# DLRM tower: the last tile's pair products on column tiles of 32 in parts of 48 and 80 samples, and a single vector as a tile's last group

**Trace summary.** How to read it: one execution, slowest core, us unless ns; L and a number is a source line. 1 busy time by engine, 2 the same in 40 slices (tenths; PEclk the granted TensorE clock), 3 DMA queues, 4 the chain that set the end, 5 groups by cost and what they waited for, 6 DMA issues and landing times.

```text
span 116.6 us, 3542 instructions
## 1 busy us (share of the span) xinstructions
PE 103.4 (89%) x1436; PEld 85.5 (73%) x1436; DVE 75.6 (65%) x203; ACT 73.4 (63%) x182; POOL 72.4 (62%) x80
## 2 busy tenths in 40 slices
PE   4498999999988969599999999699996998996992
PEld 4154768778666659399978898589885986996990
DVE  3399999999999999999970176801489112487011
ACT  5983079998855735999937079953499614386111
POOL 3777777777777777867777777777777760000000
PEclk9999999999999999999999999999999999999999
DMA  2999989693476999322202212112222110000000
GB/s 67 287 250 235 240 200 243 149 236 83 109 210 158 216 227 237 79 51 60 56 24 63 55 45 68 51 49 63 55 55 65 48 45 23 6 8 0 0 0 1
DMA packets 6078, 12.00 MB, mean 103 GB/s; under 512 B 2525, under 2 KB 3041, under 8 KB 6046
## 3 DMA queue, kind: packets, MB, share of 16 engines
q1 hardware_dynamic: 3772, 7.10, 24.8%
q0 software_dynamic: 2272, 4.66, 16.4%
q10 hardware_dynamic: 18, 0.02, 0.1%
HBM read 11.62 MB, written 0.00 MB: 100 GB/s over the span
## 4 chain that ended last, share of the span: by engine, by line
DVE 44%; PE 34%; issue 12%; ACT 3%; POOL 2%; DMA 2%; ACTq 1%; DVEq 0%
DVE one_hot L545 30%; PE mlp L743 14%; DVE pairs L391 5%; PE gram L713 5%; DVE hot_part L554 4%; PE gram L705 3%; PE tp L654 3%; DVE pairs L386 2%; POOL emb L336 2%; DMA emb<-in_tbl,ids_sb 2%; ACT w_pair L471 2%; PE gram L685 2%; PE mlp L758 2%; PE tp L758 2%; PE gram L758 2%
## 5 line engine op out<-in xcount | busy, mean ns | idle before, releaser
L336 POOL DMA_INDIRECT emb<-in_tbl,ids_sb x71 | 71.4, 1006 | 22.5 <-issue 21.0
L685 PE MATMUL gram<-one_hot,hot_part 125*128 125x512 f32 (+1 forms) x152 | 38.8, 408 | 0.8 <-DVE hot_part L554 0.8
L545 DVE TENSOR_SCALAR one_hot<-hot_rel 125x512 fp32r<-125x512 f16 (+1 forms) x76 | 34.3, 451 | 4.1 <-ACT hot_rel L403 1.8
L685 PEld LDWEIGHTS gram<-one_hot,hot_part 125*128 125x128 f32 x152 | 28.9, 200 | 8.4 <-DVE hot_part L554 1.9
L431 ACT COPY vecT<-tp 128x384 f32<-128x384 f32 (+3 forms) x29 | 20.3, 787 | 1.5 <-PE tp L654 1.3
L743 PE MATMUL mlp<-pairs,w_pair 128*128 128x128 f32 x160 | 19.1, 276 | 1.9 <-DVE pairs L391 1.9
L743 PEld LDWEIGHTS mlp<-pairs,w_pair 128*128 128x128 f32 x160 | 18.3, 192 | 2.3 <-issue 2.2
L415 ACT CAST hot_part<-hot_tab 125x1024 fp32r<-125x1024 f32 (+2 forms) x9 | 9.4, 1049 | 11.7 <-PE gram L685 7.9
L391 ACT COPY pairs<-gram 27x80 f32<-27x80 f32 x68 | 14.7, 216 | 0.9
L391 DVE COPY pairs<-gram 27x80 f32<-27x80 f32 x60 | 14.5, 241 | 0.9
L713 PE MATMUL gram<-vecT 128*32 128x26 f32 x768 | 11.1, 194 | 3.0 <-issue 1.3
(11 more groups left out here) (49 smaller groups left out, 67.4 us busy)
## 6 DMA issues: line engine op xcount, KB each, us to landing
hot_tab<-in_tbl SPq DMA_DIRECT2D x7, 448.0 KB
emb<-in_tbl,ids_sb POOLq DMA_INDIRECT x71, 3.1
hot_tab<-in_tbl SPq DMA_DIRECT2D x2, 560.0 KB
w_dense<-in_W_top SPq DMA_DIRECT2D x2, 256.0 KB
w<-in_W_top SPq DMA_DIRECT2D x1, 512.0 KB
hot_tab<-in_tbl SPq DMA_DIRECT2D x7, 52.0 KB
dense<-in_r_dense_features SPq DMA_DIRECT2D x1, 256.0 KB, 7.9
hot_tab<-in_tbl SPq DMA_DIRECT2D x2, 65.0 KB
```

Of the source, the lines that this page charges most:

```text
L336: nc.gpsimd.indirect_dma_start(emb[:, t % 2, COLD.index(f), :], None, tables[f], bass.IndirectOffsetOnAxis(ids_sb[:, t, f:f + 1], 0)).then ...
L545: nc.vector.tensor_scalar(one_hot_of(k, c), hot_rel[:, k % RELS, 0:wide(k)], float(c), None, ALU.is_equal).then_inc(one_hot_set, 1)
L685: last = nc.tensor.matmul(hot_psum(k), hot_part[:, k % 2, part, c, :], one_hot_of(k, c), start=(part, c) == steps[0], stop=(part, c) == st ...
```

**Old kernel.**

| what | value |
|---|---|
| time, median of 3 runs (lowest, highest) | 118.72 us (118.66, 120.17) |
| profiled execution: its own time | 118.85 us |
| profiled execution: its span | 116.6 us |
| TensorE matmul (PE) busy | 103.4 us, 89% |
| VectorE (DVE) busy | 75.6 us, 65% |
| ScalarE (ACT) busy | 73.4 us, 63% |
| GpSimd (POOL) busy | 72.4 us, 62% |
| chain that ended last, by engine | DVE 44%, PE 34%, issue 12% |

**Reference program.**

```python
e = stack([tbl_f[ids[:, f]] for f in range(26)], axis=1)      # (512, 26, 128)
sd = einsum('bfd,bd->bf', e, dense)                           # 26 products with the dense vector
ss = einsum('bfd,bgd->bfg', e, e)                             # all pairs of features
pairs = ss[:, iu, ju]                                         # upper triangle, 325 pairs
h = concatenate([dense, sd, pairs, dense], axis=1)
h = maximum(h @ W_top1 + b_top1, 0)                           # 512 wide
h = maximum(h @ W_top2 + b_top2, 0)                           # 256 wide
y = h @ W_top3
```

**Patch.** The last tile's products were made two samples at a time on column tiles of 64 (128x64 weights against 52 columns), in two parts of 64 samples, with the dense part of layer 1 between the two. They are now made one sample at a time on column tiles of 32 (128x32 against 26 columns), as in the other tiles, in a part of 48 samples and a part of 80, which lies in two banks, and the dense part of layer 1 comes behind both. The number of idle matmuls ahead of the last layer 1 falls from 9 to 7. The group of vectors 4, 5 and 6 becomes a group of 4 and 5 and a group of 6 alone, in every tile, so each tile has one group more to turn and to copy. In the last tile the group of 6 is turned behind `layer3(2)`.

```diff
+    PARTS = [[(0, GPB), (GPB, GPT)]] * (NT - 1) + [[(0, 12), (12, GPT)]]
-    BUSY = 9
+    BUSY = 7
-    SLOTS = [[21, 22, 23, DENSE], [17, 18, 19, 20], [12, 13, 15, 16], [8, 9, 10], [4, 5, 6], [0, 1, 2]]
+    SLOTS = [[21, 22, 23, DENSE], [17, 18, 19, 20], [12, 13, 15, 16], [8, 9, 10], [4, 5], [6], [0, 1, 2]]
-    AFTER = [[0], [1], [2], [3], [4, 5], []]
+    AFTER = [[0], [1], [2], [3, 4], [5, 6], []]
...
             def grams(t, g):
...
-                if t == NT - 1:
-                    for i in range(GPB):
-                        for half in range(2):
-                            b = samples(t, g, 2 * half).start + 2 * i
-                            two = slice(b, b + 2)
-                            last = nc.tensor.matmul(two_banks[g][P // 2 * half:P // 2 * (half + 1), i, 0:2 * F],
-                                                    vecT[:, two, :].rearrange("p b s -> p (b s)"),
-                                                    vecT[:, two, 0:F], start=True, stop=True)
-                    last.then_inc(gram_done, 1)
-                    return
-                for i in range(GPB):
+                first, end = PARTS[t][g]
+                for i in range(end - first):
                     for s in range(SPG):
                         b = samples(t, g, s).start + i
-                        last = nc.tensor.matmul(gram[BANK_OF[t][g]][QUAD * s:QUAD * (s + 1), i, 0:F],
+                        last = nc.tensor.matmul(IN_BANKS[t][g][QUAD * s:QUAD * (s + 1), i, 0:F],
                                                 vecT[:, b, :], vecT[:, b, 0:F], start=True, stop=True)
                 last.then_inc(gram_done, 1)
...
             transposes(1, 3)
             transposes(1, 4)
+            transposes(1, 5)
             layer1_pairs(0, 1)
...
             transposes(2, 3)
             transposes(2, 4)
+            transposes(2, 5)
             layer1_pairs(1, 1)
...
             transposes(3, 4)
             layer3(2)
+            transposes(3, 5)

             grams(3, 0)
+            grams(3, 1)
             layer1_dense(3)
-            grams(3, 1)
             busy(BUSY, tp[0][:, 0])
```

More of the change, by code:

```diff
@@ L58, in dlrm_tower @@
     BANKS = 4
-    BANK_OF = [[0, 1], [2, 3], [0, 1]]
     NR = QUAD - NV
@@ L89, in dlrm_tower @@
     PAUSE = 1
+    PARTS = [[(0, GPB), (GPB, GPT)]] * (NT - 1) + [[(0, 12), (12, GPT)]]
     ON_SCALAR = [[range(3), range(2)]] + [[range(2), range(2)]] * (NT - 1)
     ON_SCALAR_BY = [len(s) for of_tile in ON_SCALAR for s in of_tile]
-    BUSY = 9
+    PARTS_BY = [sum(len(of_tile) for of_tile in PARTS[:t]) for t in range(NT + 1)]
+    BUSY = 7
     ONES_BY = [sum(HCS[:k]) for k in range(NH + 1)]
@@ L108, in dlrm_tower @@
     GROUPS_BY = [sum(GROUPS[:t]) for t in range(NT + 1)]
-    LONE_GROUP = [5, 3, 3, 3]
+    LONE_GROUP = [6, 3, 3, 3]
     assert all(len(slots_of(t, q)) < 4 for t, q in enumerate(LONE_GROUP)) and set(LONE) <= set(SLOTS[0] + SLOTS[1])
-    AFTER = [[0], [1], [2], [3], [4, 5], []]
+    AFTER = [[0], [1], [2], [3, 4], [5, 6], []]
     assert len(AFTER) == NF and sum(AFTER, []) == list(range(GROUPS[0]))
@@ L192, in dlrm_tower @@
         gram = [grams_all[:, i] for i in range(BANKS)]
-        two_banks = [grams_all[:, 2 * g:2 * g + 2].rearrange("p b g x -> p (b g x)")
-                     .rearrange("p (g x) -> p g x", x=2 * PITCH) for g in range(NG)]
+        in_two = [grams_all[:, i:i + 2].rearrange("p b g x -> p (b g) x") for i in (0, 2)]
+        IN_BANKS = [[gram[0], gram[1]], [gram[2], gram[3]], [gram[0], gram[1]], [gram[2], in_two[0]]]
         mlp = [ps(f"mlp{i}", [P, 4, P]) for i in range(2)]
@@ L356, in free_bank @@
         def free_bank(t, g):
-            return gram[BANK_OF[t][g]].rearrange("p g x -> p (g x)")
+            return gram[2 * (t % 2) + g].rearrange("p g x -> p (g x)")
         def h2_psum(t, n):
@@ L369, in lone_psum, with block_of, samples, copy_extra @@
             return tp[(GROUPS_BY[t] + LONE_GROUP[t]) % 2][0:1, 3]
-        def block_of(t, g, s, rows):
-            if t == NT - 1:
[L374 to L383, removed]
-            chunks = NC if j == 0 else NX - NC
[L386 to L392, removed]
+        def block_of(t, part, s, rows):
+            first, end = PARTS[t][part]
+            return IN_BANKS[t][part][QUAD * s:QUAD * s + rows, 0:end - first, 0:F]
+        def samples(t, part, s):
+            first, end = PARTS[t][part]
+            at = t * P + s * GPT
+            return slice(at + first, at + end)
+        def copy_extra(copy, t, part, s, j):
+            chunks = NC if j == 0 else NX - NC
+            return copy(pairs[QUAD * j:QUAD * (j + 1), 0:chunks, samples(t, part, s)],
+                        block_of(t, part, s, QUAD)[:, :, NK + NC * j:NK + NC * j + chunks].rearrange("p g c -> p c g"))
+        def copy_columns(copy, t, part, s, j):
+            return copy(pairs[QUAD * j:QUAD * j + NV, :, samples(t, part, s)],
+                        block_of(t, part, s, NV)[:, :, j:NK:SPG].rearrange("p g c -> p c g"))
         @block.scalar
@@ L440, in pairs_out @@
             def pairs_out(t, g):
-                act.wait_ge(gram_done, t * NG + g + 1)
+                act.wait_ge(gram_done, PARTS_BY[t] + g + 1)
                 for s in ON_SCALAR[t][g]:
@@ L446, in pairs_out @@
                     if j == 1:
-                        act.wait_ge(extra_act, 2 * sum(ON_SCALAR_BY[:t * NG + g + 1]))
+                        act.wait_ge(extra_act, 2 * sum(ON_SCALAR_BY[:PARTS_BY[t] + g + 1]))
                     for s in ON_SCALAR[t][g]:
@@ L496, in _ @@
             slots_out(1, 4)
+            slots_out(1, 5)
             pairs_out(1, 0)
@@ L505, in _ @@
             slots_out(2, 4)
+            slots_out(2, 5)
             pairs_out(2, 0)
@@ L514, in _ @@
             slots_out(3, 4)
-            for g in range(NG):
-                pairs_out(3, g)
+            slots_out(3, 5)
+            pairs_out(3, 0)
+            pairs_out(3, 1)
             h1_out(3)
@@ L571, in pairs_out @@
             def pairs_out(t, g):
-                dve.wait_ge(gram_done, t * NG + g + 1)
+                dve.wait_ge(gram_done, PARTS_BY[t] + g + 1)
                 for s in range(len(ON_SCALAR[t][g]), SPG):
@@ L577, in pairs_out @@
                     if j == 1:
-                        dve.wait_ge(extra_dve, 2 * sum(SPG - n for n in ON_SCALAR_BY[:t * NG + g + 1]))
+                        dve.wait_ge(extra_dve, 2 * sum(SPG - n for n in ON_SCALAR_BY[:PARTS_BY[t] + g + 1]))
                     for s in range(len(ON_SCALAR[t][g]), SPG):
@@ L690, in grams @@
             def grams(t, g):
-                k = t * NG + g
                 pe.wait_ge(vec_set, GROUPS_BY[t + 1])
@@ L694, in grams @@
                 if t >= 2:
-                    copied = NG * t if t == NT - 1 else NG * (t - 2) + g + 1
+                    copied = PARTS_BY[t] if t == NT - 1 else PARTS_BY[t - 2] + g + 1
                     pe.wait_ge(pairs_act, copied)
@@ L738, in layer1_pairs @@
                 pe.wait_ge(lone_in[t], 16)
-                pe.wait_ge(pairs_act, NG * (t + 1))
-                pe.wait_ge(pairs_dve, NG * (t + 1))
+                pe.wait_ge(pairs_act, PARTS_BY[t + 1])
+                pe.wait_ge(pairs_dve, PARTS_BY[t + 1])
                 for n in (2 * half, 2 * half + 1):
```

**Forecast.** From the last tile's products on, one chain of products, VectorE's copies and layers was taken to bound the kernel; -0.7 (earlier first part) + 0.8 (last-tile group) + 1.1 (hold-ups in tiles 1 and 2) = +1.2 us, 119.9 us, range 118.3 to 120.9.

**After the run.** The edit cost 4.3% of the run time.

The kernel after the change took 124.61 us (median of 4 runs, 123.97 to 125.86) against 119.03 us for the kernel before on the same chip (4 runs, 118.66 to 120.17). The ratio is 1.0434, 95% interval 1.0326 to 1.0542: slower, by 5.6 us between the medians. The highest run after, 125.86 us, was in a slower state and is left out of the ratio, which compares the means 124.39 and 119.22 us. The profiled execution took 124.98 us, with a span of 122.9 us; that of before took 118.85 us with a span of 116.6 us.

A forecast was written before the change was run, and what follows sets the result against it.

The forecast's parts named there:

- The first part is ready in 1.45 instead of 2.08 us, a gain of 0.7 with the wait that goes.: Last tile: 48 samples ready in about 1.45 us against 2.08 for 64, and VectorE's 0.1 us wait goes: -0.7 us.
- VectorE copy both parts without a pause: Last tile: VectorE's copies of both parts run without a pause, some 6.0 us, a sum that stays.
- The pace at which 64 samples had run in earlier tiles: Last tile's first part: 32-column products of earlier tiles, 1.9 to 2.0 us for 64 samples, set the 1.45 us for 48.
- In the last tile the extra group costs 0.8 us.: Last tile: the group turned behind layer 3 of the tile before, then copied, makes the first product about 0.8 us later.
- The single vector holds TensorE up by 0.8 and 0.7 us in tiles 1 and 2, and 0.4 of it is absorbed.: Tiles 1 and 2: turning waits for the copy of the group two before; 1.5 us together, 1.1 comes through.
- the slack of 0.4 us: Tile 2: copies end at 89.93, layer 1 starts at 90.39 because gathers were late, so 0.4 us of hold-up is absorbed.

**Why the prediction was wrong.**

The time was forecast as 119.9 us, between 118.3 and 120.9; it was 124.61 us. The direction held, the size did not.

**The main cause.** The loss of 4.3% is the sum of two parts, each measured alone. The extra group of vectors costs 2.3 to 3.1% (121.98 us against 118.75 us with it alone, the lower figure without the highest of the four runs): TensorE must wait for ScalarE at the single vector in tiles 1 and 2 and starts the last tile's products later. The new products cost 1.6% (120.6 us against 118.75 us with them alone): TensorE's instructions are not there in time, it pauses for 2.2 to 2.6 us, and VectorE, which the last tile hangs on, waits with it. In the profiled executions 4.5 us of the lag of 6.3 us stand ahead of the last tile's products, the rest behind their start.

**"The first part is ready in 1.45 instead of 2.08 us, a gain of 0.7 with the wait that goes."** This step failed: instead of a gain of 0.7 us the stretch from the first product to layer 1 grew by 1.58 us, from 8.34 to 9.92 us. The first part was in fact quicker than forecast: VectorE began to copy 1.07 us after the first product, against 2.12 us before, so 1.05 us were gained. But the forecast had VectorE copy both parts without a pause and gave no reason why the second part would be there in time. The pace at which 64 samples had run in earlier tiles, 1.8 to 2.1 us for 256 instructions, was taken from stretches with slow work on both sides; in the last tile 512 instructions follow each other. After 256 of them in 1.28 us TensorE stood still for 2.45 us, and VectorE waited 2.36 us. That the pause belongs to the instruction stream is shown: 64 instructions added at the very start moved it by 32 matmul records, from after 246 to after 214 of 256. With half of the products left out, so half of the instructions, and the same copies, there was no pause, and the last tile took 7.11 us from its first product to layer 1 instead of 9.92 us. That the stream waits for new instructions rests on the packets of 16.4 KB on the DMA queue named `instruction`: with the whole change TensorE went on 2.6 us after such a packet began at 102.9 us, and again 2.6 us after one began at 106.6 us (1.37 us for the packet itself and 1.3 us more). Why no packet began earlier is not shown. The kernel before had a pause of this kind as well, 1.28 us in the products of tile 0, which ended 3.0 us after a packet on this queue began; the forecast passed over it. The Trainium skill (Runtime: NRT & Kernel Launch, Instruction fetch mechanics) says that instructions are refilled in blocks of 16 KiB, which are 256 instructions, and that the crossing from one block to the next is mostly hidden. The block agrees with the trace, 128 matmul and 128 weight-load records between the pauses; that it is hidden does not hold here, where 256 instructions ran in 1.28 us and the pause after them was 2.45 us.

**A term that was missing: the clock.** Behind the pause the granted clock was 0.50 for 3.4 us. The idle matmuls then took 0.22 us a record instead of 0.13 us and ended later than VectorE's copies, at 113.5 us, so they became the last thing that layer 1 waited for: it began 0.55 us after VectorE's last copy instead of 0.14 us. The other 0.21 us of the step of +0.62 us is VectorE's larger second part. Layer 1 took 4.98 instead of 4.70 us. The idle matmuls, which are there to keep the clock up, ran too late to do it and held up the path themselves.

**"In the last tile the extra group costs 0.8 us."** This was right: the step from layer 1 of tile 2 to the first product grew by 0.87 us, both in the whole change and with the extra group alone. With the group in the last tile only, this step grew by 0.87 us as well, and the one run at full clock was 0.7 us over before.

**"The single vector holds TensorE up by 0.8 and 0.7 us in tiles 1 and 2, and 0.4 of it is absorbed."** The mechanism was right, the sizes were too small. The trace shows the wait for ScalarE's copy (0.68 and 0.67 us) plus the matmul with its handover: 1.02 and 0.86 us in the whole change, 0.96 and 0.9 us with the extra group alone. Of the slack of 0.4 us hardly any was left over: in the profile of the extra group alone the lag fell from 1.53 to 1.40 us. In the whole change it grew there from 3.05 to 3.62 us, as two further pauses for instructions (0.19 and 0.71 us) fell into the products of tile 2.

**What the sum left out: the early part is not the same in every run.** The profiled execution with the extra group alone was 2.2 us over before, the median of its runs 3.2 us. The eighth look-up table reached SBUF at 44.99 us in the profile of before, and at 42.35 to 46.88 us in the seven others. Where it came late, TensorE waited at layer 1 of tile 0 for copies of ScalarE: 1.10 us with the table at 45.76 us (the new products alone), 2.02 us at 46.73 us (the group changed in the last tile only) and 2.70 us at 46.88 us (the whole change, where it is the first 1.17 us of the lag); before, at 44.99 us, it did not wait. In the kernel before such lateness can be soaked up by TensorE's wait for the gathers ahead of layer 1 of tile 2 (1.0 us): with the new products alone layer 1 of tile 0 began 0.75 us late and layer 1 of tile 2 only 0.02 us late. The hold-ups of the extra group fill this wait. In the whole change, and with the group in the first three tiles only, TensorE no longer waited for the gathers there at all, so the early lateness came through to the end. In the second of these the lateness of 1.28 us was not the table's: it had a longer pause without a releaser (1.91 us against 1.28 us) and half the granted clock for 3.4 us near 50 us. Whether the changed order of the early groups makes the table itself late, or whether that is chance, stays open: the kernel with the group changed in the last tile only, which leaves the early part alone, had it late too (46.73 us), and the kernel with the extra group alone had it earliest of all (42.35 us).

**What to carry to other kernels.**

Smaller tiles of TensorE's array mean more instructions for the same work. Count them in the longest stretch that runs without a wait, and look in the profile before for pauses that nothing ends: here 256 ran in 1.28 us and the next were not there for another 2.45 us, while the form with half as many instructions, with other work between, never waited. An extra group on a ring of two PSUM buffers makes TensorE wait for the copy of the group two before it, in the same buffer, and cost 0.9 to 1.0 us each time here, where no other work stood between; cut a group only where something does. And count the slack that a wait gives once only: what a change uses up of it no longer covers the lateness of something else.

**What the runs showed of the hardware that had not been expected.**

- TensorE paused for 2.18, 2.45 and 2.63 us in the last tile's products of three kernels. In two of them exactly 128 matmul and 128 weight-load records lay between this pause and a shorter one ahead of it. Between the ends of the two pauses in the last tile lay 3.73 us (105.51 to 109.24) and 3.45 us (100.75 to 104.20, with the new products alone). The kernel before had packets on the instruction queue at 99.6 and 103.7 us, 4.1 us apart, and did not pause there.
- A packet of 16.4 KB on the instruction queue took 1.37 us, and TensorE went on 1.3 us after its end, 2.6 us after it began. Over seven such pauses (four with the whole change, two with the new products alone, one with the instructions shifted) this last time was 2.3 to 2.7 us.
- 128 records of products on two of four column tiles took 2.26 us, 214 on all four 2.28 us: the column tiles work side by side. Per record it was 18 ns on two and 11 ns on four.
- After 2.24 and 2.02 us without work in the middle of the kernel TensorE ran slower as well: the granted clock was 0.50 from 58.2 to 61.6 us, and 20 records of layer 1 took 3.62 instead of 2.46 us.
